# Experts that weight their rows and add them to a node table with an accumulating scatter

**Trace summary.** The page is one execution under the profiler, slowest core; times in us unless marked ns, Lnnn a source line. Parts: engine busy times, 40 slices in busy tenths (PEclk is TensorE's granted clock), DMA queues, the critical chain, the costliest instruction groups (busy, mean ns, idle before and its releaser), DMA issues. The chain is left out here.

```text
span 5071.7 us, 61975 instructions
## 1 busy us (share of the span) xinstructions
PE 2800.1 (55%) x12860; PEld 2387.0 (47%) x12860; DVE 2179.6 (43%) x8426; ACT 1071.9 (21%) x3840; POOL 2475.2 (49%) x2599
## 2 busy tenths in 40 slices
PE   0037577735899992527983552444444555532781
PEld 0014577733899992317882432333322333321781
DVE  3224544433444443521113464555546666761002
ACT  0001011101222220001110112444423444420230
POOL 2321677773666666031003206777727777723115
PEclk9569555557555555558996855555566677765895
DMA  3010333332322324014352002222313333311432
GB/s 115 7 52 21 78 99 100 100 102 50 87 81 83 80 80 92 1 49 136 121 182 82 23 0 44 55 56 55 55 34 88 99 99 99 98 33 51 138 119 86
DMA packets 220416, 384.00 MB, mean 76 GB/s; under 512 B 79413, under 2 KB 132160, under 8 KB 220222
## 3 DMA queue, kind: packets, MB, share of 16 engines
q0 software_dynamic: 111248, 289.19, 21.8%
q1 hardware_dynamic: 91694, 77.36, 5.1%
q10 hardware_dynamic: 17280, 15.74, 0.9%
HBM read 329.00 MB, written 53.08 MB: 75 GB/s over the span
## 5 line engine op out<-in xcount | busy, mean ns | idle before, releaser
L809 POOL DMA_INDIRECT sage_rows<-table_y,sage_idx x960 | 977.8, 1019 | 427.2 <-issue 283.2
L1880 PE MATMUL g_ps<-g_scaled,ident 128*128 128x132 f32 (+1 forms) x1920 | 625.1, 499 | 786.2 <-ACT g_scaled L1866 785.4
L1880 PEld LDWEIGHTS g_ps<-g_scaled,ident 128*128 128x128 f32 x1920 | 467.7, 301 | 944.1 <-ACT g_scaled L1866 519.5
L1790 POOL DMA_INDIRECT g_rows<-table_l,g_idx x480 | 463.8, 966 | 310.0 <-DMA g_idx<-slots 164.3
L1790 POOL DMA_INDIRECT g_rows<-table_g,g_idx x480 | 516.2, 1075 | 184.2 <-issue 145.0
L1866 ACT ACTIVATE g_scaled<-g_rows,g_weight 128x66 f32<-128x66 f32 (+1 forms) x1920 | 535.4, 361 | 0.4 <-PE g_ps L1880 0.3
L918 PE MATMUL kf_m<-v,kf_feat 128*128 (+2 forms) x2000 | 404.2, 382 | 120.9 <-DVE kf_feat L881 120.8
L918 PEld LDWEIGHTS kf_m<-v,kf_feat 128*128 128x128 f32 (+1 forms) x2000 | 392.5, 311 | 134.0 <-issue 127.7
L992 PEld LDWEIGHTS qf_y<-mix,qf_featT 128*128 128x128 f32 (+1 forms) x2000 | 448.2, 334 | 0.0
L992 PE MATMUL qf_y<-mix,qf_featT 128*128 128x33 f32 (+1 forms) x2000 | 435.2, 390 | 0.0
L1339 PE MATMUL e_ps_h<-e_xT,e_wi 128*128 128x128 f32 x2944 | 372.7, 286 | 72.1 <-DMA e_wi<-in_L_ffn_w_dram 38.1
(11 more groups left out here) (447 smaller groups left out, 3407.2 us busy)
## 6 DMA issues: line engine op xcount, KB each, us to landing
e_wi<-in_L_ffn_w_dram SPq DMA_DIRECT2D x54, 512.0 KB, 4.3
sage_rows<-table_y,sage_idx POOLq DMA_INDIRECT x960, 2.8
e_xin<-sorted_x POOLq DMA_DIRECT2D x120, 128.0 KB, 2.3
sorted_y<-e_out ACTq DMA_DIRECT2D x120, 128.0 KB, 1.7
e_wo<-in_L_ffn_w_dram SPq DMA_DIRECT2D x27, 512.0 KB, 4.1
sorted_x<-clear_zero SPq DMA_DIRECT2D x1, 8192.0 KB, 23.3
e_wi<-in_L_ffn_W_dram SPq DMA_DIRECT2D x16, 512.0 KB, 3.9
e_wo<-in_L_ffn_W_dram SPq DMA_DIRECT2D x16, 512.0 KB, 4.1
```

The lines of the kernel that those rows point to most:

```text
L809: nc.gpsimd.indirect_dma_start(rows_[:, q % SAGE_RING, u, :], None, table, bass.IndirectOffsetOnAxis(ap=idx[:, q // 4, k:k + 1], axis=0)). ...
L1790: nc.gpsimd.indirect_dma_start(rows_[:, q, u, :], None, table, bass.IndirectOffsetOnAxis(ap=idx[:, q // 4, k:k + 1], axis=0)).then_inc(gat ...
L1880: last = nc.tensor.matmul(ps[k % BANKS][:, 0:W], c.ident[:], scaled[:, k % 2, u, :], start=(u == 0), stop=(u == GROUP - 1))
```

**Old kernel.**

| | us |
|---|---|
| time, median of 3 runs | 5079.99 |
| the profiled execution, its time | 5073.34 |
| its span | 5071.7 |
| TensorE busy | 2800.1 (55%) |
| GpSimd busy | 2475.2 (49%) |
| VectorE busy | 2179.6 (43%) |
| ScalarE busy | 1071.9 (21%) |

**Computes.**

```python
# layer 0: 16 experts, hidden 512
probs = softmax(xn @ gate_w + gate_b)
top_probs, top_idx = top_k(probs, 2)
top_probs = top_probs / sum(top_probs)
y = sum over the two e of  top_prob_e * ((silu(xn @ w1[e]) * (xn @ w2[e])) @ w3[e])
x = x + y
# layer 1: 8 experts, hidden 512, weights not renormed
y = sum over the two e of  top_prob_e * (gelu(xn @ W1[e] + b1[e]) @ W2[e] + b2[e])
x = x + y
```

**Patch.** Each row of the sorted table becomes 258 values wide: 256 features, the row of the node it belongs to, and its weight. The rows of x are written to a table (`home0`, `home1`) while the gate is computed. `experts` weights each tile and adds its rows to that table with one accumulating indirect DMA; these run one after the other. Padding rows go to rows of the table that nothing reads. `combine` is replaced by one copy of the table, to SBUF in layer 0 and to the output in layer 1. The number of tiles is read from a register that `route` fills. Tiles are loaded by ScalarE's queue, two tiles ahead. In layer 0 the first products wait for each of the two weights by itself. The tables are cleared on ScalarE's queue, and only the end of `slot_lists` waits for that.

```diff
+            sp.wait_ge(g.cleared, 64)
...
+        homed = s(name + "_homed")
+
+        def bring_home(pool):
+            for t in range(T):
+                nc.gpsimd.indirect_dma_start(home, bass.IndirectOffsetOnAxis(ap=ids[:, t:t + 1], axis=0), g.x[:, t, :], None).then_inc(homed, 16)
+            pool.wait_ge(homed, 16 * T)
+
+        project(nc, s, c, name + "g", 2, wg, [(0, ne)], fill, take_dve, None, 0, aside=bring_home)
...
-                for k, (slot, n) in enumerate([(q, t) for t in range(T) for q in (r.slot1, r.slot2)]):
-                    rows_n = P if n < T - 1 else TAIL
-                    if k == 0:
-                        pool.wait_ge(index, 2)
-                    nc.gpsimd.indirect_dma_start(g.sorted_x, bass.IndirectOffsetOnAxis(ap=slot[0:rows_n, n:n + 1], axis=0),
-                                                 g.xn[0:rows_n, n, :], None).then_inc(sent, 16)
+                for k, slot in enumerate((r.slot1, r.slot2)):
+                    pool.wait_ge(index, k + 1)
+                    for t in range(T):
+                        rows_n = P if t < T - 1 else TAIL
+                        nc.gpsimd.indirect_dma_start(sorted_x, bass.IndirectOffsetOnAxis(ap=slot[0:rows_n, t:t + 1], axis=0),
+                                                     g.xn[0:rows_n, t, :], None).then_inc(sent, 16)
                 pool.wait_ge(sent, 16 * 2 * T)
...
-                for e, slot in ((one, r.slot1), (two, r.slot2)):
-                    lk(v.tensor_tensor(e[:], e[:], pos[:], ALU.mult))
-                    lk(v.tensor_reduce(sl[:], e[:], AX, ALU.add))
-                    v.tensor_copy(slot[:], sl[:]).then_inc(index, 1)
+                v.tensor_copy(g.xn[:, :, D].bitcast(I32), ids[:])
+                v.tensor_copy(g.xn[:, :, D + 1], r.w1[:])
+                lk(v.tensor_tensor(one[:], one[:], pos[:], ALU.mult))
+                lk(v.tensor_reduce(sl[:], one[:], AX, ALU.add))
+                v.tensor_copy(r.slot1[:], sl[:]).then_inc(index, 1)
+                lk(v.tensor_tensor(two[:], two[:], pos[:], ALU.mult))
+                lk(v.tensor_reduce(sl[:], two[:], AX, ALU.add))
+                lk(v.tensor_copy(r.slot2[:], sl[:]))
...
+                lk(v.tensor_scalar(over[0:1, 0, 0:1], tli[0:1, ne - 1:ne], 1.0, None, ALU.add))
+                lk(v.tensor_copy(r.pairs[:, 1:2], over[0:1, 0, 0:1]))
+                lk(v.tensor_single_scalar(r.pairs[:, 1:2], r.pairs[:, 1:2], 1, ALU.arith_shift_right))
+                lk(v.tensor_single_scalar(r.pairs[:, 0:1], r.pairs[:, 1:2], -1, ALU.add))
...
+                ve.wait_ge(sent, 16 * T)
+                v.tensor_copy(g.xn[:, :, D + 1], r.w2[:]).then_inc(index, 1)
...
             step(0, 0, 0, first=True)
-            with eng.Fori(0, (tiles - 2) // 2) as j:
+            n = eng.value_load(g.route.pairs[0:1, 0:1], min_val=FEWEST, max_val=tiles // 2 - 1)
+            with eng.Fori(0, n) as j:
                 step(2 * j + 1, 1, j)
                 step(2 * j + 2, 0, j + 1)
-            step(tiles - 1, 1, tiles // 2 - 1, last=True)
+            step(2 * n + 1, 1, n, last=True)
+            return n
...
-                            sp.dma_start(wi[n][:, k], one(w_in[n]).rearrange("o (b p) f -> p (o b) f", p=P)).then_inc(loaded_in[k], 16)
+                            sp.dma_start(wi[n][:, k], one(w_in[n]).rearrange("o (b p) f -> p (o b) f", p=P)).then_inc(loaded_in[n][k], 16)
...
         @block.gpsimd
         def _(pool):
-
-            with pool.Fori(0, tiles // 2) as j:
-                for k in range(2):
-                    i = 2 * j + k
-                    pool.wait_ge(turned_s, done(i) - 2)
-                    settle(pool, c)
-                    pool.dma_start(xin[:, k, :], g.sorted_x[bass.ds(i * P, P), :]).then_inc(loaded_x[k], 16)
+            def step(i, k, n, first=False, last=False):
+                if not first:
+                    pool.wait_ge(sent_home, i * 16)
+                    pool.sem_inc(freed, 1)
+                pool.wait_ge(taken, done(i))
+                settle(pool, c)
+                nc.gpsimd.indirect_dma_start(home, bass.IndirectOffsetOnAxis(ap=note[:, k, 0:1].bitcast(I32), axis=0),
+                                             out[:, k, :], None, compute_op=ALU.add).then_inc(sent_home, 16)
+
+            pool.sem_inc(freed, 2)
+            n = steps(pool, step)
+            pool.wait_ge(sent_home, (n + 1) * 32)
+            settle(pool, c)
...
-                pe.wait_ge(loaded_in[k], (n + 1) * (16 * (nw + more)))
                 pe.wait_ge(copied, done(i))
                 pe.wait_ge(ready, done(i) - 2)
                 for m in range(nw):
+                    pe.wait_ge(loaded_in[m][k], (n + 1) * (16 * (1 + more)))
...
             for k in range(2):
-                ac.sem_inc(stored[k], 16)
+                ac.dma_start(xin[:, k, :], sorted_x[k * P:(k + 1) * P, :]).then_inc(loaded_x[k], 16)
...
                 nc.scalar.copy(xT[:, k, :], ps_t[:, 0:D]).then_inc(copied, 1)
-
-            def store(i, k):
-                ac.wait_ge(taken, done(i))
+                ac.wait_ge(noted, i + 1)
                 settle(ac, c)
-                ac.dma_start(g.sorted_y[bass.ds(i * P, P), :], out[:, k, :]).then_inc(stored[k], 16)
+                ac.dma_start(xin[:, k, :], sorted_x[bass.ds((i + 2) * P, P), :]).then_inc(loaded_x[k], 16)
...
-                if not first:
-                    store(i - 1, 1 - k)
-                if last:
-                    store(i, k)
...
+            def mark(i, k, n):
+                ve.wait_ge(loaded_x[k], (n + 1) * 16)
+                ve.wait_ge(freed, i + 1)
+                nc.vector.tensor_copy(note[:, k, :], xin[:, k, D:WIDE]).then_inc(noted, 1)
+
             def take(i, k, n):
                 ve.wait_ge(made, done(i))
-                ve.wait_ge(stored[k], (n + 1) * 16)
+                ve.wait_ge(noted, i + 1)
+                got = ps_o[k][:, 0:D]
                 if more:
-                    ins = nc.vector.tensor_tensor(out[:, k, :], ps_o[k][:, 0:D], bias_out[:, k, :], ALU.add)
-                else:
-                    ins = nc.vector.tensor_copy(out[:, k, :], ps_o[k][:, 0:D])
-                ins.then_inc(taken, 1)
+                    nc.vector.tensor_tensor(sums[:, k, :], got, bias_out[:, k, :], ALU.add).then_inc(weighed, 1)
+                    ve.wait_ge(weighed, i + 1)
+                    got = sums[:, k, :]
+                nc.vector.tensor_scalar(out[:, k, :], got, note[:, k, 1:2], None, ALU.mult).then_inc(taken, 1)
 
             def step(i, k, n, first=False, last=False):
+                mark(i, k, n)
...
-def combine(nc, s, c, name, g, out=None):
...
+def fetch(nc, s, name, home, to):
+
+    got = s(name + "_got")
+    with nc.Block() as block:
+        @block.sync
+        def _(sp):
+            sp.dma_start(to, home).then_inc(got, 16)
+            sp.wait_ge(got, 16)
...
-            combine(nc, s, c, "c0", g)
+            route(nc, s, c, "r0", g, 16, TILES0, g.gate_w0, g.gate_b0, True, c.place, g.home0, g.sorted0)
+            experts(nc, s, c, "e0", g, TILES0, 512, [g.e0_w1, g.e0_w2], g.e0_w3, ACT.Silu, g.home0, g.sorted0)
+            fetch(nc, s, "c0", rows(g.home0[0:T * P, :]), g.x[:])
...
-            combine(nc, s, c, "c1", g, g.out)
-
-
-def clear_sorted(nc, s, g):
-
-    zeroed, stored = s("clear_zeroed"), s("clear_stored")
-    with nc.sbuf_tensor("clear_zero", [P, D], F32) as zero, nc.Block() as block:
+            route(nc, s, c, "r1", g, 8, TILES1, g.gate_w1, g.gate_b1, False, c.nid, g.home1, g.sorted1)
+            experts(nc, s, c, "e1", g, TILES1, 512, [g.e1_w1], g.e1_w2, ACT.Gelu, g.home1, g.sorted1, g.e1_b1, g.e1_b2)
+            fetch(nc, s, "c1", g.home1[0:N, :], g.out)
...
         @block.vector
         def _(ve):
+            nc.vector.tensor_copy(c.place[:], c.node[:])
             nc.vector.memset(zero[:], 0.0).then_inc(zeroed, 1)
-
-        @block.sync
-        def _(sp):
-            sp.wait_ge(zeroed, 1)
-            sp.dma_start(rows(g.sorted_x), zero[:].unsqueeze(1).to_broadcast([P, TILES0, D])).then_inc(stored, 16)
-            sp.wait_ge(stored, 16)
+            ve.wait_ge(zeroed, 1)
+            nc.vector.tensor_scalar(zero[:, D:D + 1].bitcast(I32), c.part[:], float(ZROW), None, ALU.add).then_inc(zeroed, 1)
+
+        @block.scalar
+        def _(ac):
+            ac.wait_ge(zeroed, 2)
+            for to, tiles in ((g.sorted0, TILES0 + 2), (g.sorted1, TILES1 + 2)):
+                ac.dma_start(rows(to), zero[:].unsqueeze(1).to_broadcast([P, tiles, WIDE])).then_inc(g.cleared, 16)
+            for to in (g.home0, g.home1):
+                ac.dma_start(to[T * P:(T + 1) * P, :], zero[:, 0:D]).then_inc(g.cleared, 16)
```

More of the change, by code:

```diff
@@ L510, in uses, with project @@
     return same.index(u), len(same)
-def project(nc, s, c, name, kin, weight, parts, fill, take_dve, take_act, links, store=None):
+def project(nc, s, c, name, kin, weight, parts, fill, take_dve, take_act, links, store=None, aside=None):
```

(88 more changed lines are left out.)

**Effect.** New time over old: 1.0157, so slower.

The changed kernel takes 5160.81 us (median of 4 runs, 5154.23 to 5161.43) against 5078.43 us (4 runs of the kernel before beside it): 82 us slower, ratio 1.0157 with a 95% interval of 1.0139 to 1.0175. The span of the profiled execution went from 5071.7 to 5151.4 us, by 79.7.

What follows compares the result with a forecast made beforehand. Layer 0 was taken as bound by TensorE, layer 1 by the new loop through the scatter's landing. Savings of 214 us against 117 given back: 5080 - 214 + 117 = 4983; predicted 4985 us, 8 in 10 between 4895 and 5075.

Steps and rivals of the forecast that it cites:

- In layer 0 the loop is 5.4 us, and TensorE's 6.2 covers it: Layer 0 experts: waiting for the scatter of tile i-2 makes a 5.4 us loop, hidden under TensorE's 6.2, costing nothing.
- Layer 1: 6.7 us per tile: Layer 1 experts: take, scatter, wake-ups, load issue, activations and copy make 6.7 us per tile; 53 tiles give back 117 us.
- The clear, 23.3 us that sorting waited for, runs beside it: Kernel start: sorting no longer waits for the clear, which saves 23.3 us.
- The combine stages: End of each layer: plain copies of 13 and 20 us replace stages of about 68 and 107 us, net 142 us less.
- Empty tiles: Experts of both layers: about 57 and 53 tiles instead of 64 and 56, saving about 40 and 13 us.
- The 10 us for first products that wait for one weight only: Experts: first matmuls that wait for one weight only may save 10 us.
- Router, extra vector work and last scatters: Bubble between a router's two scatters, extra vector work and the last scatters: together a cost of about 14 us.
- The forecast's rival: Layer 1 TensorE clock halved, or adding scatter landing after 6 us: both layers stretch, near 5120 us; any slower outcome 0.14.

**Why the prediction was wrong.**

The main cause of the measured outcome: in the changed kernel each tile of both expert stages waits for an adding scatter to land. VectorE notes a tile only when the scatter two tiles back has landed, ScalarE starts a tile's activations only behind that note, and the take that feeds the next scatter comes behind both. The takes went from 6.19 to 7.69 us apart in layer 0 and from 4.55 to 6.99 in layer 1; times 57 and 53 that is 86 + 129 = 215 us. What the change gives back, 130 us of combine stages and 46 us of empty tiles, does not cover it, and the start adds 25. With the note and ScalarE's wait for it moved behind the tile's work, and the scatters left as they were, the kernel took 5020.2 us instead of 5160.8, less than the 5082.9 of the kernel before. With the adding left out, so that the scatters land after 2.4 us instead of 3.8, it took 5042.9. So the scatters' single file and their bytes alone do not make the kernel slower than before; that a tile's work stands behind a landing does.

Point by point; the sum of the forecast was 97 us less, and 82 more were measured (79.7 in the profiled spans). The forecast saw that a tile would wait for a landing; it had the length of that loop wrong where it mattered most:

- "In layer 0 the loop is 5.4 us, and TensorE's 6.2 covers it": this step failed, by 86 us. The loop was put under TensorE's own pace, so nothing was charged for it. In the trace a turn has, on average over 55 tiles, 1.0 us from a note to ScalarE's activation, 0.63 to VectorE's product, 0.61 to the take, which stands behind the product in VectorE's queue, 1.26 to the scatter, and 4.3 from the scatter's start to the next note. That makes 7.8 us for one tile; the row of takes gives 7.69. The terms that the forecast named for layer 1 had 3 us for the landing, about 1 for wake-ups and the issue of a load (1.0 and, behind the take, 0.78 here), and none for the product, which only layer 0 has. The landing was off by most, 1.3 us: the next note came 3.9 us on average after a scatter's start, or 5.1 where first weights were being issued around that start. With only ScalarE's wait taken out of it, the turn fell to 6.69.
- "Layer 1: 6.7 us per tile": 6.99 measured, 129 us where 117 were forecast. The size was nearly right, but by luck. The sum took the chain from the end of one second product over the scatter, the note and the activations to the next first product as one tile's time. The trace shows that this chain is 8.1 us long, that TensorE's own step of 5.6 us belongs to the loop too, and that the loop spans two tiles: 13.7 us for two. The longer chain and the halving nearly cancelled.
- "The clear, 23.3 us that sorting waited for, runs beside it": this step failed, by 48 us. The first gather of x came 25 us later, not 23 earlier. The clear had doubled to 16 MB, two of ScalarE's issues for it took 22.4 and 24.9 us instead of about 0.5, and the barrier at the block's end held every engine for ScalarE. With three of the four issues moved into the next block the kernel took 5142.9 us, 18 less; VectorE then waited 18.8 us for the exchange of edge keys beside the clear instead of 3.4, and 34.4 for the loads of edges where the kernel before has 19.5, so moving the issue out of the barrier frees only part. The Trainium skill, "DMA: Bandwidth & Descriptors", section "Issuing engines are not separate DMA queues", says that transfers started by different engines run on the same 16 DMA engines and interleave. That trace agrees in that the exchange, issued by SyncE, was slowed to 18.8 us and ended at 66.2 us, just behind ScalarE's last clearing issues at 66.0; how finely the two interleave is not shown.
- The combine stages: 142 us forecast, 45.2 + 85.1 = 130 measured. The copies took 12 us each, not 13 and 20; what was missing is the end of the experts, 12.5 us in each layer from the last take over the last scatters to the issue of the copy.
- Empty tiles: 57 and 53 were assumed, 58 and 54 ran, so 6 x 6.19 + 2 x 4.55 = 46 us instead of 53. The 10 us for first products that wait for one weight only can't be seen, since TensorE waited for the loop instead.
- Router, extra vector work and last scatters: 14 forecast; the first two alone measured 3.3 + 8.9 = 12, and the last scatters are in the 130 above.
- The forecast's rival was a clock of TensorE halved in layer 1, or an adding scatter that lands after 6 us; with either it put the time near 5120. The median scatter landed after 3.8 us, and 6.0 was the slowest. The halved clock did not come either. The window from 4800 to 4950 us, of before and of after (us; busy us of TensorE, weight loads, VectorE, ScalarE and GpSimd; then the granted clock, the DMA share and GB/s):

```profile
4800.00:4950.00 150.00, 131.87 (x846) 122.31 (x845) 14.01 (x33) 45.32 (x162) 17.69 (x33) 0.93 0.39 120
```

```profile
4800.00:4950.00 150.00, 100.00 (x542) 88.45 (x541) 20.27 (x65) 29.43 (x105) 33.65 (x22) 0.86 0.43 96
```

TensorE was busy 100 of 150 us instead of 132, and the granted clock went from 0.93 to 0.86 of full: mostly still the 2.4 GHz level.

With the two waits moved, layer 1 kept 5.95 us per tile, where scatter behind scatter was estimated at 5. Its chain of waits shows why: the load of a tile had moved behind a take along with the note, and its transposes waited 43.8 of 200 us for it. What stays open is how much an earlier load would give back; no run made one.

**What to carry to other kernels.**

When a change takes a stage away and puts its transfer into a pipelined loop, write down the closed loop: every instruction that stands between one landing and the next issue, in the order of each engine's queue, the work of other engines included, and divide by the number of tiles that one turn spans. A wait that only protects a buffer belongs at the end of an engine's step, behind the work that doesn't need it; moving two such waits was worth 141 us here, with the same transfers. Look at what moves along with the wait: here the load of a later tile did, and became layer 1's next loop. A large transfer "in the background" is in the background only if the engine that issues it isn't needed at the next barrier and nothing small follows it soon.

**What the runs showed of the hardware that was not expected.**

- An indirect scatter of 128 rows of 1 KB that adds held GpSimd 1.55 us and landed 3.8 us after its issue; the same scatter without adding 0.96 and 2.4 us. The slowest adding one of the changed kernel took 6.0 us. It was slower where first weights were being issued around its start: in layer 0 the next note then came 5.1 us after it instead of 3.9. The Trainium skill, "DMA: Bandwidth & Descriptors", section "Rules for kernel authors", states that an accumulating DMA reads its destination and writes it later with nothing holding the bytes in between, so that the earlier DMA's semaphore has to be waited for. The kernel keeps to that, and no run here let two of them overlap.
- An issue on ScalarE's queue is not always short: the first two clearing issues together held ScalarE 22.9 us and the next two 25.4, where the single 8192 KB clear of the kernel before held its engine 0.46 us.
